# A two-layer graph network with a mixture of experts: smaller tiles at both ends, several inner chunks per FFN step

**Trace summary.** One profiled execution on the slowest core, in us unless ns is written; L12 is line 12 of the kernel. 1 busy time (PEld: TensorE's weight loads), 2 busy tenths in 40 slices (PEclk: granted clock), 3 DMA queues, 4 the chain that ended last, 5 costly groups with the idle time before them and its releaser, 6 DMA issues.

```text
span 2759.2 us, 44173 instructions
## 1 busy us (share of the span) xinstructions
PE 2279.5 (83%) x16195; PEld 1380.6 (50%) x16325; DVE 1806.6 (65%) x4532; ACT 1134.5 (41%) x1835; POOL 1692.1 (61%) x1678
## 2 busy tenths in 40 slices
PE   0137999999999999999999635678888888878997
PEld 0134555555555555555468534445544444444566
DVE  8576777777777778777667544356555555556666
ACT  4023445454444444444556511233333333333466
POOL 3677657566575575664330077777777777777740
PEclk9998999999999999999999855699998999999999
DMA  5633333333333333332220222222222222222210
GB/s 207 252 105 111 104 101 110 95 111 100 95 115 89 102 110 94 106 104 74 71 62 17 92 52 62 52 63 71 69 70 59 63 70 69 62 59 70 65 52 11
DMA packets 115778, 237.82 MB, mean 86 GB/s; under 512 B 30290, under 2 KB 69452, under 8 KB 115044
## 3 DMA queue, kind: packets, MB, share of 16 engines
q0 software_dynamic: 66560, 163.68, 21.5%
q1 hardware_dynamic: 48996, 71.26, 7.5%
HBM read 209.16 MB, written 25.67 MB: 85 GB/s over the span
## 4 chain that ended last, share of the span: by engine, by line
PE 41%; POOL 29%; DVE 13%; issue 12%; DMA 2%; ACT 2%; DVEq 0%; POOLq 0%; another core or an unknown queue 0%; SPq 0%; ACTq 0%
POOL ring L593 29%; PE psH L686 15%; PE psY L717 15%; PE psM L781 4%; DVE hsc L1293 2%; DVE hid L1287 2%; PE psE L668 2%; DMA ring<-table,src_s 2%; PE psM L733 1%; ACT hid L1476 1%; PE psM L741 1%; PE psE L670 1%; PE psE L676 1%; DVE ohbuf L1093 1%; DVE xn L1178 1%
## 5 line engine op out<-in xcount | busy, mean ns | idle before, releaser
L593 POOL DMA_INDIRECT ring<-table,src_s x1664 | 1662.4, 999 | 913.4 <-issue 643.0
L686 PE MATMUL psH<-xnT,wbuf 128*128 128x512 f16 (+2 forms) x4032 | 907.5, 362 | 3.6 <-ACT hid L1476 1.7
L717 PE MATMUL psY<-hsc,wbuf 128*128 128x512 f16 (+2 forms) x4032 | 890.6, 357 | 9.4 <-DVE acc L1126 5.0
L1476 ACT ACTIVATE hid<-psH,b,scl 128x512 f32<-128x512 f32 (+2 forms) x672 | 486.4, 724 | 918.8 <-PE psH L686 916.4
L1287 DVE TENSOR_TENSOR hid<-hid,psC 128x512 f32<-128x512 f32 (+2 forms) x672 | 416.0, 619 | 482.7 <-ACT hid L1476 292.0
L717 PEld LDWEIGHTS psY<-hsc,wbuf 128*128 128x128 f16 x4032 | 387.8, 99 | 418.8 <-issue 29.4
L686 PEld LDWEIGHTS psH<-xnT,wbuf 128*128 128x128 f16 x4032 | 379.4, 102 | 315.3 <-issue 33.6
L676 PE MATMUL psE<-ohbuf,ring 128*128 128x40 f32 x1664 | 255.3, 308 | 217.0 <-DMA ring<-table,src_s 212.9
L1293 DVE TENSOR_TENSOR hsc<-hid,hsc 128x512 f16<-128x512 f32 (+2 forms) x672 | 415.6, 618 | 0.3 <-ACT hsc L1484 0.3
L1484 ACT ACTIVATE hsc<-hid 128x512 f16<-128x512 f32 (+2 forms) x672 | 380.6, 566 | 14.7 <-DVE hid L1287 14.3
L676 PEld LDWEIGHTS psE<-ohbuf,ring 128*128 128x128 f32 x1664 | 240.5, 219 | 271.6 <-DMA ring<-table,src_s 264.6
(11 more groups left out here) (161 smaller groups left out, 1779.0 us busy)
## 6 DMA issues: line engine op xcount, KB each, us to landing
ring<-table,src_s POOLq DMA_INDIRECT x1664, 2.5
wbuf<-w_in SPq DMA_DIRECT2D x2, 4096.0 KB, 20.9
wbuf<-x_in SPq DMA_DIRECT2D x7, 896.0 KB, 12.6
table<-ring SPq DMA_DIRECT2D x7, 896.0 KB, 3.6
feat<-table SPq DMA_DIRECT2D x11, 512.0 KB, 4.1
xin<-x_in SPq DMA_DIRECT2D x11, 512.0 KB, 3.6
x_d<-x SPq DMA_DIRECT2D x11, 512.0 KB, 3.3
xin<-x_d SPq DMA_DIRECT2D x11, 512.0 KB
```

What stands on the lines that cost most here:

```text
L593: pool.indirect_dma_start(out=l.ring[:, g % l.R, k, :], out_offset=None, in_=l.table, in_offset=bass.IndirectOffsetOnAxis(ap=src_s[:, c:c ...
L686: last = mm(psH[n % 2][:, 0:l.TT[t]], l.w1(e, i, k, c), x[:, j, k, 0:l.TT[t]], start=(k == 0 and m == 0), stop=(k == KD - 1 and m == 2))
L717: last = mm(psY[d][:, 0:l.TT[t]], l.w2(e, i, c, d), h[:, j, 0:l.TT[t]], start=False, stop=(n == l.M - 1 and m == 2))
L1476: f(hid[n % 4][:, 0:l.TT[t]], psH[n % 2][:, 0:l.TT[t]], (ACT.Relu, ACT.Gelu)[l.i], scale=l.un_up, bias=l.b1[:, n // l.HC, n % l.HC:n % l.H ...
```

**Starting point.**

| what | value |
|---|---|
| median of three runs | 2764.91 us (2764.23 to 2765.69) |
| the profiled execution, its own time | 2761.11 us |
| its span | 2759.2 us |
| TensorE busy | 2279.5 us (83%) |
| VectorE busy | 1806.6 us (65%) |
| GpSimd busy | 1692.1 us (61%) |
| ScalarE busy | 1134.5 us (41%) |
| chain that ended last | PE 41%, POOL 29%, DVE 13%, issue 12% |
| indirect gathers | 1664, 999 ns mean |

**Reference program.**

```python
x = x + gnn0(layernorm(x), edge_weight1)   # h = [mean over edges of w * feat[src], feat] @ W.T + b
x = x + moe0(layernorm(x))                 # relu, inner width 512, top-2 softmax of the gate
x = x + gnn1(layernorm(x), edge_weight)    # h = relu(x@Wp.T+bp); agg = sqrt(segment_sum(w * h[src]**2))
x = x + moe1(layernorm(x))                 # x + sum_e comb[:, e] * (gelu(x @ w1[e] + b1[e]) @ w2[e] + b2[e])
```

**Patch.** Tile sizes: the first layer now has tiles of 2, 2, 3, 3, then nine of 4, then 2 and 1; the second has eight of 4, eight of 2 and one of 1. A tile of b blocks takes `min(HC, 4 // b)` inner chunks per FFN step, so a step is up to 512 columns wide on ScalarE and VectorE whatever the tile (HC is 4 in the first layer and 2 in the second); the numbers of the places between the steps stay in units of chunks. The features of the start stage move out of the FFN's weight buffer into a buffer that later holds work tiles. The weights of the first layer are loaded from the scalar queue during the start stage, their largest values and scales are taken at earlier groups, the float16 remainder of the table goes from GpSimd to VectorE, all of the normalising goes to ScalarE, and the features are loaded ahead of the edge data. At the end of the first layer the last results are stored ahead of the load of the second layer's weights.

```diff
-ENDS = (([], [2, 2, 1]), ([], [2, 2, 1]))
+ENDS = (([2, 2, 3, 3], [2, 1]), ([], [2] * 8 + [1]))
-LEAD = 1200
+LEAD = 1700
+HB = 3
+AHEAD = 2
+WLOAD = 3
...
-        wbuf = sb("wbuf", [P, (2 * NX + 1) * SLOT[0]])
+        wbuf = sb("wbuf", [P, (2 * NX + AHEAD) * SLOT[0]])
...
-        x0 = wbuf[:, 0:sh.NROW * D].rearrange("p (j d) -> p j d", d=D)
+        work = sb("work", [P, sh.NROW * D])
+        x0 = work[:, :].rearrange("p (j d) -> p j d", d=D)
...
+                self.CH = [min(self.HC, SUB // b) for b in self.BT]
+                self.MT = [self.M // c for c in self.CH]
+                self.MB = [sum(self.MT[:t]) for t in range(self.NT + 1)]
...
-                self.at_mags = ((3, 4, 6, 7), (2, 3, 4, 5))[i]
-                self.at_scales = (10, 8)[i]
-                self.at_reduce = 10
+                self.at_mags = ((0, 0, 0, 1), (2, 3, 4, 5))[i]
+                self.at_scales = (4, 8)[i]
+                self.at_b2 = (7, 11)[i]
+                self.at_reduce = (3, 10)[i]
...
+            def places(self, t):
+                r = self.CH[t]
...
+                take, bias, lin, norm, gate, comb = (1, 2, 3, 7, 9, 13) if r == 1 else (2, 3, 5, 8, 10, 14)
+                return Places(take, bias, lin, norm, gate, comb, r, r + 1)
...
+                results(l.NT - 1)
                 if l.i == 0:
-                    sp.wait_ge(l.hid_used, l.M * l.NT)
+                    sp.wait_ge(l.hid_used, l.MB[l.NT])
                     sp.dma_start(L[1].raw(0, NX), a["w1_1"]).then_inc(L[1].w1_loaded, 16)
                     sp.dma_start(L[1].raw(NX, NX), a["w2_1"]).then_inc(L[1].w2_loaded, 16)
-                results(l.NT - 1)
...
-            for i in range(NX7):
-                pool.wait_ge(s_t0h, i + 1)
-                pool.tensor_tensor(stg[i % 2][:, :, D:2 * D], x0[:, i * XR:(i + 1) * XR, :],
-                                   stg[i % 2][:, :, 0:D], ALU.subtract).then_inc(s_t0l, 1)
...
             def up(l, t, n):
-                e, c, x = n // l.HC, n % l.HC, xnT[t % 2]
-                wait(pe, l.hid_active, l.M * t + n - 1)
-                for k in range(KD):
-                    for m, (i, j) in enumerate(PARTS):
-                        last = mm(psH[n % 2][:, 0:l.TT[t]], l.w1(e, i, k, c), x[:, j, k, 0:l.TT[t]],
-                                  start=(k == 0 and m == 0), stop=(k == KD - 1 and m == 2))
+                x, w, g = xnT[t % 2], l.TT[t], l.K(t, n)
+                wait(pe, l.hid_active, g - 1)
+                for q, v in enumerate(l.parts_of(t, n)):
+                    e, c = v // l.HC, v % l.HC
+                    for k in range(KD):
+                        for m, (i, j) in enumerate(PARTS):
+                            last = mm(psH[g % 2][:, q * w:(q + 1) * w], l.w1(e, i, k, c), x[:, j, k, 0:w],
+                                      start=(k == 0 and m == 0), stop=(k == KD - 1 and m == 2))
...
+            def t0_low(i):
+                dve.wait_ge(s_t0h, i + 1)
+                tt_(stg[i % 2][:, :, D:2 * D], x0[:, i * XR:(i + 1) * XR, :], stg[i % 2][:, :, 0:D],
+                    ALU.subtract).then_inc(s_t0l, 1)
...
             def scale(l, t, n):
+                r, w = l.CH[t], l.TT[t]
...
+                h = hid[l.K(t, n) % HB][:, 0:r * w].rearrange("p (q n) -> p q n", q=r)
+                tt_(h, h, rep(psC[:, 0:w], 1, r), ALU.mult).then_inc(l.hid_scaled, 1)
...
             t0_deviation(0)
             for i in range(NX7):
+                t0_scaled(i)
                 if i + 1 < NX7:
                     t0_deviation(i + 1)
-                t0_scaled(i)
+                t0_high(i)
+                if i == WLOAD:
+                    act.dma_start(L[0].raw(0, NX), a["w1_0"]).then_inc(L[0].w1_loaded, 16)
+                    act.dma_start(L[0].raw(NX, NX), a["w2_0"]).then_inc(L[0].w2_loaded, 16)
```

More of the change, by code:

```diff
@@ L35, with __init__ @@
 XR = 7
-XA = 4
-LEAD = 1200
+LEAD = 1700
 HS = 3
+HB = 3
+AHEAD = 2
+WLOAD = 3
+class Places:
+    def __init__(self, take, bias, lin, norm, gate, comb, back, result, dev=0, normed=0, feat=0, copied=0,
+                 project=0, projected=0, tokens=0, squared=0):
+        self.take, self.bias, self.lin, self.norm, self.gate, self.comb = take, bias, lin, norm, gate, comb
+        self.back, self.result, self.dev, self.normed, self.feat = back, result, dev, normed, feat
+        self.copied, self.project, self.projected = copied, project, projected
+        self.tokens, self.squared = tokens, squared
 class Shape:
@@ L137, in build_program, with part_of_work @@
         SLOT = (KD * HC0 * P, KD * HC1 * P)
-        wbuf = sb("wbuf", [P, (2 * NX + 1) * SLOT[0]])
+        wbuf = sb("wbuf", [P, (2 * NX + AHEAD) * SLOT[0]])
         wbuf_h = wbuf[:, :].bitcast(F16)
-        x0 = wbuf[:, 0:sh.NROW * D].rearrange("p (j d) -> p j d", d=D)
+        work = sb("work", [P, sh.NROW * D])
+        x0 = work[:, :].rearrange("p (j d) -> p j d", d=D)
+        taken = [0]
+        def part_of_work(n):
+            taken[0] += n
+            assert taken[0] <= sh.NROW * D
+            return work[:, taken[0] - n:taken[0]]
         b1_0 = sb("b1_0", [P, NX, HC0])
@@ L189, in build_program @@
         xin = sb("xin", [P, SUB, D])
[L190 to L196, removed]
+        featT = part_of_work(KD * T).rearrange("p (k n) -> p k n", k=KD)
+        feat = part_of_work(SUB * D).bitcast(F16).rearrange("p (s d) -> p s d", s=SUB)
+        res = [part_of_work(SUB * D).rearrange("p (s d) -> p s d", s=SUB) for _ in range(2)]
+        xn = part_of_work(SUB * D).rearrange("p (s d) -> p s d", s=SUB)
+        xnT = [part_of_work(KD * T).bitcast(F16).rearrange("p (c k n) -> p c k n", c=2, k=KD) for _ in range(2)]
+        hid = [part_of_work(T) for _ in range(HB)]
+        hsc = [part_of_work(T).bitcast(F16).rearrange("p (c n) -> p c n", c=2) for _ in range(HS)]
         yT = sb("yT", [P, KD, T])
@@ L215, in build_program @@
         m4 = sb("m4", [P, 4, SUB])
-        gt = sb("gt", [P, SUB, NX, NX])
-        eq = sb("eq", [P, SUB, NX, NX])
+        gt, eq = (part_of_work(SUB * NX * NX).rearrange("p (s e j) -> p s e j", s=SUB, e=NX) for _ in range(2))
         mask = sb("mask", [P, SUB, NX])
@@ L357, in plan @@
             def plan(self):
-                steps = [[] for _ in range(self.M * self.NT + 2)]
+                steps = [[] for _ in range(self.MB[self.NT] + 2)]
                 self.begun = [[] for _ in range(4)]
@@ L449, in _ @@
                 sp.dma_start(dst, a[s]).then_inc(s_const, 16)
-            for i in range(2, NX7):
+            for i in range(4, NX7):
                 t0_load(i)
@@ L705, in down @@
                 gs = l.at(*at)
[L706 to L718, removed]
+                s, r = at[1], l.CH[at[0]] if at[0] < l.NT else 1
+                more = at[0] < l.NT - 1
+                taking = more and l.i == 1 and at[0] > 0 and s == l.places(at[0]).lin // r
+                pe.wait_ge(l.hid_lo, l.K(t, n) + 1)
+                for q, v in enumerate(l.parts_of(t, n)):
+                    e, c = v // l.HC, v % l.HC
+                    for d in range(KD):
+                        for m, (i, j) in enumerate(PARTS):
+                            if (q, d, m) == (0, 0, 1) and more and r == 1 and s + 2 == l.M:
+                                pe.wait_ge(l.comb_ready, at[0] + 2)
+                            if (q, d, m) == (0, 0, 1) and taking:
+                                pe.wait_ge(l.out_ready, l.CB[at[0]])
+                            if (q, d, m) == (0, 1, 0) and gs:
+                                pe.wait_ge(l.onehot_ready, gs[-1] + 1)
+                            if (q, d, m) == (0, 1, 2) and gs:
+                                pe.wait_ge(l.window_added, gs[0])
+                            last = mm(psY[d][:, 0:w], l.w2(e, i, c, d), h[:, j, q * w:(q + 1) * w],
+                                      start=False, stop=(v == l.M - 1 and m == 2))
                 last.then_inc(l.hid_used, 1)
@@ L830, in _ @@
                     last = t == l.NT - 1
-                    for n in range(l.M):
-                        if n + 2 < l.M:
+                    at, own = l.places(t), l.CH[t] == l.HC
+                    for n in range(l.MT[t]):
+                        behind = n + 2 - l.MT[t]
+                        if own and n + 1 < l.MT[t]:
+                            spread_weights(l, t, n + 1)
+                        if behind < 0:
                             up(l, t, n + 2)
                         elif not last:
-                            up(l, t + 1, n + 2 - l.M)
+                            up(l, t + 1, behind)
                         if n:
@@ L839, in _ @@
                         elif t:
[L840 to L843, removed]
+                            down(l, t - 1, l.MT[t - 1] - 1, (t, n))
+                        if not own and behind < 0 and (n + 2) * l.CH[t] % l.HC == 0:
+                            spread_weights(l, t, (n + 2) * l.CH[t] // l.HC)
+                        if l.CH[t] == 1 and behind == 0 and not last:
```

(186 more changed lines are left out.)

174 lines of the change are left out of this document (74 added, 100 removed).

**After the run.** The edit hardly moved the run time (-0.22%).

The changed kernel takes 2757.87 us (median of 34 runs, 2751.64 to 2761.38) against 2763.53 us for the kernel before (34 runs): a ratio of 0.9978, with a 95% interval of 0.9973 to 0.9983. It is faster, by 5.7 us, where 95 us were forecast.

The account below looks back on a forecast made before the run. Bounds in turn: table, gather and tile 0's chain until the first FFN matmul, TensorE in the first layer, then GpSimd's gathers. Start 55, between layers 6 and end 34 sum to 95 us: 2670 us, 2640 to 2705 at 8 in 10.

Parts of the forecast that it names:

- Tiles of two blocks at the end of the second layer: End of the second layer: two-block tiles, 44 us of gather each, remove most of 30 us by which TensorE was behind.
- wider steps: End of the second layer: they save a few us on each of the last three tiles, within 34 us for this end.
- strongest rival: Second layer: two-block tiles take 57 us, not 44, eight adding 104 us; start gives little; 2785 us; slower overall given 0.05.
- Nine edge groups fewer before tile 0: Start: tile 0 is half as large, needing 11 edge groups instead of 20; nine at 5.2 us are 47 us.
- its chain to the first FFN matmul: Start: tile 0's chain from its linear layer to its first FFN matmul, 32 us, loses perhaps 8 us.
- The table some 12 us earlier: Start: the table, stored at 80 us, is ready some 12 us earlier, features loaded first and no weight load behind it.
- Of the 67 us of the start 55 last: First layer: 55 of 67 us last, as gathering a block takes 22 us against TensorE's 27, so the gather paces early tiles.
- The last table store no longer shares the queue with the weights: Between the layers: the store's 8 us fall to about 2, 6 us gained.

**Why the prediction was wrong.**

- **The main cause: two chunks per step in the second layer.** With one chunk per step there, and all else as changed, the kernel takes 2702.3 us instead of 2757.9. In the wide steps almost every step ends with the sums of an edge group, and the next step's down matmuls stop after 5 of 12 where VectorE has not yet added them. VectorE comes to that only after a wide activation (1.03 us for two chunks), a wide scaling and a wide split, at worst behind a reload of ScalarE's table of 1.28 us. Between 2440 and 2620 us, among tiles of two blocks, TensorE waited 25.7 us there, in 15 waits, and 0.4 us with one chunk per step (narrow steps). The wait has a reason: VectorE reads the sums from the PSUM bank that TensorE writes next. The Trainium skill ("PSUM — Partial Sum Buffer", "PSUM bank collisions raise a hardware error") says that two engines must not use one bank in the same partitions at once, whatever the address; no run here shows such a collision.

- **The clock adds to it.** Behind a wait of 2.68 us the granted clock was at half (1.2 of 2.4 GHz), and 12 up matmuls took 2.77 us instead of 1.47. Over the same 180 us the clock was 0.85 with wide steps and 0.95 with narrow ones. The Trainium skill ("TensorE: Matmul & The Clock Gate", "HAM oscillation — how this bites in real kernels") describes a kernel whose waits, there for transfers, bring the clock down again at every tile; this trace agrees in that the clock fell behind waits of 2.68 and of 2.77 us, here for VectorE. Moving only the wait, by 6 matmuls or 0.66 us, gave 21.2 us and a clock of 0.91, while the waits hardly became less, 23.8 us in the same stretch; that points at the clock for much of the 21.2 us, but how the 55.6 us divide between the waits and the clock was not separated.

- **Tiles of two blocks at the end of the second layer, at GpSimd's pace, should take most of 30 us from its end, and wider steps should save a few us more, 34 us in all: wrong, and the step that failed.** The first half came true only without the wide steps, and the second had the wrong sign. With wide steps a tile took 47.9 us (a quarter of 2440.96 to 2632.40, between linear layers), the gather of its 8.5 edge groups 44 us, so a backlog grew: the gather lost 11 us and the end grew from 102.5 to 117.1 us, 26 us lost. With narrow steps the gather took 1075.5 us (1079.9 before) and the end 77.8 us: 29 us gained, near the 34. The forecast took the wide steps to save fixed cost on ScalarE and VectorE and put the waits that they make at nothing; the saving is small (VectorE is busy 1802.5 us with wide steps in the second layer, 1813.4 without) and lies off the path, and the step is also the unit by which TensorE runs ahead of the other two. The prediction named the same stage as its strongest rival, with 57 us for a tile of two blocks instead of 44: it had the direction, with 47.9 measured, but gave the gate chain and the edge sums as the cause, which tiles of the same size with narrow steps, 39.5 us each (a fifth of 2427.61 to 2625.24), refute. How its 2785 us come from its terms it does not say: 104 us on top of the 2670 are 2774, and a start that gives little adds up to 55 more.

- **Nine edge groups fewer before tile 0, 47 us, and its chain to the first FFN matmul 8 us shorter: right, the chain by more.** With the old first tiles in the changed kernel the linear layer of tile 0 came at 198.2 us, with the new ones at 151.6, 46.6 us sooner, and from there to the FFN it took 22.0 us instead of 34.3.

- **The table some 12 us earlier, with the features loaded first and no weight load behind it: wrong.** The table was stored 5.6 us sooner, and that was gone at the linear layer of tile 0 (198.2 against 195.2 us, with equal tiles). The weight load now runs beside the table's stores: the window from 40 to 60 us has a DMA share of 1.00 and 424 GB/s, and one store of 896 KB took 11.81 us where the last of before took 4.66. Then VectorE spent 13.1 us, from 80.3 us on, on three reductions of the weights before it made the one-hots of the second edge group. That these two used up the gain is read from the trace; no run took either out.

- **Of the 67 us of the start 55 last, since the gather sets the pace for a while: mis-sized, and for another reason.** 53 us at the first FFN matmul were 25 us at the end of the first layer. The gather did not set the pace: TensorE waited for gathered rows 0.5 us between 170 and 550 us. Up to about block 12.25 of the FFN the changed kernel took 373.9 us from the first FFN matmul, where 340.4 us were taken before. In that stretch it waited 14.8 us for window sums and 3.5 for the gate of the next tile, where before it waited 5.6 for gathered rows and little else. It also had 64 edge groups to sum, where before it had 53 (513 and 425 matmuls of 80 columns, 8 a group), some 6 us more with 0.59 us for the matmuls of one group: sums that used to stand ahead of the FFN, while TensorE had nothing else to do, moved into the stretch that TensorE limits. These terms do not add up to the loss, and with narrow steps in this layer too only some 2 to 4 us came back; some of it stays open.

- **The last table store no longer shares the queue with the weights, 6 us: right but for the size;** its 7.97 us became 3.21.

- **The balance:** the small first tiles bring 33 us (2790.8 us without them), the small last tiles with narrow steps some 29; the wide steps of the second layer took 55.6 us of all gains, and 5.7 us were left. That the kernel became faster, as forecast, is what is left between a large gain and a large loss that the prediction did not see, so it says little for the prediction. With narrow steps in the second layer it takes 2702.3 us, 61 of the 95 us forecast.

**What to carry to other kernels.**

A wider step saves the engines that follow some fixed cost, but it also puts larger pieces of their work ahead of whatever the bottleneck engine waits for: before merging steps, find every wait that stands once per step, and see what now lies between it and its releaser. A stage on the bottleneck engine that is moved from before the loop into the loop is not gone, so a start that comes sooner is worth only what was idle. And where a change has several parts, a run of each part alone tells more than the sum: here one part cost nearly all that the others had gained.

**What the runs showed of the hardware.**

In the changed kernel the clock went to half behind two waits of TensorE, of 2.68 and 2.77 us. With one chunk per step in the second layer a wait of 2.87 us, from 2491.4 to 2494.3 us, did not do that. The windows of that kernel around it (stretch, length, busy by engine with instructions for PE, PEld, DVE, ACT and POOL, granted clock, DMA share, GB/s):

```profile
2488.00:2492.00 4.00, 2.46 (x22) 2.14 (x21) 3.65 (x15) 0.98 (x2) 3.08 (x4) 1.00 0.20 54
2492.00:2496.00 4.00, 1.70 (x17) 1.55 (x18) 3.41 (x14) 1.50 (x4) 2.99 (x4) 1.00 0.19 49
2496.00:2500.00 4.00, 4.00 (x40) 3.63 (x37) 2.27 (x7) 1.53 (x5) 2.88 (x4) 1.00 0.18 49
```

and of the changed kernel around its wait of 2.68 us:

```profile
2496.00:2500.00 4.00, 1.51 (x9) 1.22 (x10) 2.27 (x6) 1.47 (x3) 3.09 (x4) 0.84 0.27 77
2500.00:2504.00 4.00, 4.00 (x21) 3.44 (x21) 1.08 (x3) 1.94 (x5) 3.09 (x4) 0.50 0.23 59
2504.00:2508.00 4.00, 4.00 (x41) 3.39 (x40) 1.84 (x6) 1.54 (x2) 3.09 (x4) 0.80 0.16 44
```

So the length of one wait does not tell by itself whether the clock falls; what does was not found out. A reload of ScalarE's function table took 1.28 us each time. The Trainium skill ("ScalarE: Activation LUTs", "What ACT_TABLE_LOAD costs") calls such a load a real instruction of that engine; the trace agrees, and here it stood in the chain that TensorE waited for.
